# A graph layer's hidden matmuls, one step later and behind another group

## The chip, the cores and the metric

The kernel runs on one NeuronCore of one Trainium2 chip. The metric is device time in microseconds (us), from the runs' own clock; a profiled execution gives, beside its time, a span from its first to its last instruction and the trace that the rows below come from. Engines are called TensorE (PE in the rows; PEld is its weight load), VectorE (DVE), ScalarE (ACT), GpSimd (POOL) and SyncE (SP, which issues most loads).

## The reference

6250 nodes with 128 values each, 106250 edges with 96 values each, sorted by the node they point to:

```
sums   = segment_sum(edge_attr, col, 6250)
cnt    = segment_sum(ones, col, 6250)
e_aggr = sums / max(cnt, 1)
h = concat([x, e_aggr, u[batch]], axis=1) @ W1 + b1     # 6250 x 256
h = relu((h - mean(h)) * rsqrt(var(h) + eps) * gamma + beta)
out = layernorm(x + h @ W2 + b2)
```

`mean` and `var` run over all nodes, so no node's second layer can start before the last node's first layer is there. All numbers are 32-bit floats.

## The kernel before, in words

**Groups.** Edges come in groups of 512, 128 partitions by 4. A group's edges all point into a window of 40 nodes. TensorE sums them: a 0/1 matrix ("one-hot", edge against node of the window) is multiplied with the edge rows, eight matmuls a group, into one of five PSUM banks (`seg`, order in `BANKS`, line 41). VectorE adds the window to the running sums `acc` at an address that depends on the data (`add_group`, line 916); the addresses are loaded into registers four to five at a time (`bases`, `READ_AT`, line 40). Row 96 of `acc` holds the counts. A group may use a bank once the add of its earlier user is done.

**Steps and blocks.** 17 groups are a step; there are 12 steps and 4 groups more. After step b and the first five groups of step b+1, the sums of the 512 nodes of block b are complete. The first layer of that block ("hidden layer", 256 x 512 outputs) is computed in step b+1, between the groups:

- ScalarE's `dense` (line 491) takes the means of the x block (`mean_x`, as soon as `x_blk` has landed), then copies the counts to `cnt_rows` once the add of group 4 is done, then empties the two PSUM banks `ps_h` of the hidden layer into `hT` (`hidden_out`).
- VectorE's `block_inverse` (line 884) turns the counts to `inv_rows` in three parts, behind groups 8, 9 and 10 (`AT_INVERSE`): transpose, maximum and reciprocal, transpose back. The third part waits until the previous block's `hT` is written.
- GpSimd's `block_means` (line 426) multiplies sums by inverses into `meanT`.
- TensorE's `hidden` (line 641), behind group 14 (`AT_HIDDEN`), has two matmuls with the x columns `xT` (L633) and, once `meanT` is there, two more with `meanT` into the same banks (L638).
- VectorE's `block_statistics`, behind group 16, takes mean and variance of `hT`.

VectorE also makes the one-hots of 13 of the 17 groups, in batches (`MAKE_AT`, line 37); GpSimd makes the other four, behind group 15.

**Loads.** SyncE's `next_step` (line 324) reloads the edge ring in four parts (5, 4, 4 and 4 groups), each as soon as TensorE has used the part's groups; behind the third part, that is behind group 12, it issues `load_x` (256 KB), and at the step's end `load_xT` (256 KB), which waits for the hidden layer that uses the old columns. A step loads 3.9 million bytes.

**What sets the order.** Each engine runs its own program in order; the order is written by hand, and semaphores join the engines. Step 0 is written out (it also prepares constants); TensorE, ScalarE and SyncE run the other steps as a loop, VectorE and GpSimd have them written out. Behind the loop TensorE leaves an if/else, then treats the last full block and the 106 nodes left (lines 713 to 735), keeps itself busy (`warm_up`), and the second layer follows for all blocks.

Of the kernel before, what the change touches and what calls it, by code (L numbers as in the profile page):

```python
# [9 lines left out]
P = 128  # L10
# [4 lines left out]
W = 40  # L15
# [13 lines left out]
AT_INVERSE, AT_HIDDEN, AT_STATISTICS = (8, 9, 10), 14, 16  # L29
# [6 lines left out]
MAKE_FIRST = {-1: [(0, 1)], 0: [(0, 2)], 4: [(0, 4)], 5: [(1, 0)], 14: [(1, 1), (1, 2)]}  # L36
MAKE_AT = {3: [(0, 4)], 6: [(1, 0)], 14: [(1, 1), (1, 2)]}
# [11 lines left out]
assert MARGIN <= AT_INVERSE[0] and AT_INVERSE[-1] < AT_HIDDEN < AT_STATISTICS  # L49
# [46 lines left out]
def gnn_kernel(nc, x, xt, dst_rows, dst_cols, edge, u, w1, b1, gamma, beta, w2, b2, lowest, out):  # L96
# [4 lines left out]
    with ExitStack() as ctx:  # L101
# [186 lines left out]
        def _(sp):  # L288
# [35 lines left out]
            def next_step(b, x_too, last):  # L324
# [10 lines left out]
                if x_too and not last:  # L335
                    load_xT(b)

            fl = on_flag(sp)
            with sp.If(fl == 0):
                next_step(0, False, False)  # L340
                load_last_x()
                with sp.Fori(1, NB - 1) as b:
                    next_step(b, True, False)
                next_step(NB - 1, True, True)
# [116 lines left out]
        def _(act):  # L461
# [29 lines left out]
            def dense(d, fast=False):  # L491
# [9 lines left out]
                ins.then_inc(s_rowsc, 1)  # L501
                for j in range(2):
                    hidden_out(2 * d + j + 1, j, ps_h[j][:, :], ds(d * NPB, NPB))
# [4 lines left out]
            with act.If(fl == 0):  # L508
                with act.Fori(0, NB - 1) as d:
                    dense(d, fast=True)  # L510
            with act.Else():

                act.wait_ge(z_fill, 1)
                with act.Fori(0, NB - 1) as d:
                    dense(d)
# [5 lines left out]
            mean_x(x_last[0:LAST_N, :].unsqueeze(1), x_mean_last[0:LAST_N, :], x_junk[:, Q:Q + 1, :])  # L521
            act.wait_ge(s_mT, 1)
# [3 lines left out]
            for j in range(2):  # L526
                hidden_out(2 * d + j + 3, j, ps_h[j][:, :], slice(d * NPB, NB * NPB))
# [39 lines left out]
        def _(pe):  # L567
            def warm_up(n):

                for _ in range(n):  # L570
                    pe.matmul(ps_h[0][:, :], warm[:, 0:P], warm[:, :], start=True, stop=True)
# [58 lines left out]
            def hidden_x(d, j, rows):  # L630

                pe.wait_ge(s_hs, 2 * d + j + 1)
                pe.matmul(ps_h[j][:, :], w1x[:, j * P:(j + 1) * P], rows, start=True, stop=False)  # L633

            def hidden_e(d, j):

                pe.wait_ge(s_mTs, d + 1)
                pe.matmul(ps_h[j][:, :], w1e[:, j * P:(j + 1) * P], meanT[:, :], start=False,  # L638
                          stop=True).then_inc(s_h, 1)

            def hidden(d):
# [3 lines left out]
                for j in range(2):  # L645
                    hidden_x(d, j, xT[:, :])
                for j in range(2):
                    hidden_e(d, j)
# [7 lines left out]
            def step(b, dense):  # L656
# [446 lines left out]
```

## Time and profile before

| what | value |
|---|---|
| median of 3 runs | 224.34 us (224.01 to 225.7) |
| profiled execution: time | 224.18 us |
| profiled execution: span | 222.3 us |
| TensorE busy | 195.1 us, 88% of the span |
| VectorE busy | 131.2 us, 59% |
| GpSimd busy | 107.9 us, 49% |
| ScalarE busy | 81.0 us, 36% |
| chain of waits by line, largest | TensorE L605 31%, GpSimd L430 11%, TensorE L638 10% |

The time is 1.9 us more than the span, which is what lies around the first and last instruction. Busy shares are averages over stages: start, loop, the stretch behind it, second layer. The chain of waits is followed back from the last instruction, at each step to what released it; "issue" in it is time in which an engine waited for nothing that the profile shows. In a timeline row the bracket tells how long the engine was idle before and who is taken to have ended it.

### The profile page before, as it was taken

How to read it: one execution, taken by the hardware profiler on the slowest of the kernel's cores; microseconds unless marked ns; L12 is line 12 of the kernel's file. 1: busy time of each engine (PE TensorE's matmuls, PEld its weight loads, DVE VectorE, ACT ScalarE, POOL GpSimd, SP SyncE). 2: the span in 40 equal slices, each digit the busy share in tenths (PEclk: the TensorE clock that was granted, in tenths of full speed). 3: DMA queues.
4: the chain of work that ended last, by engine and by line, in shares of the span. 5: the costliest groups of instructions: out<-in, count | busy, mean ns of one | idle time of the engine just before them, and what ended most of it. 6: DMA issues, size and time to landing. Idle time of an engine off the chain costs nothing.

```text
span 222.3 us, 9747 instructions
## 1 busy us (share of the span) xinstructions
PE 195.1 (88%) x3679; PEld 150.2 (68%) x3679; DVE 131.2 (59%) x477; ACT 81.0 (36%) x224; POOL 107.9 (49%) x85
## 2 busy tenths in 40 slices
PE   6897699989998998989989899898999499899960
PEld 1586685949668495784948759395784454798960
DVE  2875474755746577374764747567471326578783
ACT  2000232505243150433404343151433214899961
POOL 8550904737445394544837447384453500035451
PEclk9999999999999999999999999999999959999996
DMA  5999997995959869597895959959690000013323
GB/s 123 355 341 377 364 317 266 312 365 173 382 189 372 314 214 374 176 389 254 275 368 181 379 202 338 356 175 376 186 326 29 10 3 0 0 70 123 141 107 139
DMA packets 34115, 52.50 MB, mean 236 GB/s; under 512 B 1742, under 2 KB 29256, under 8 KB 34096
## 3 DMA queue, kind: packets, MB, share of 16 engines
q1 hardware_dynamic: 33222, 51.72, 67.6%
q10 hardware_dynamic: 874, 0.55, 0.9%
q8 instruction: 8, 0.13, 0.2%
q14 instruction: 11, 0.09, 0.1%
HBM read 49.07 MB, written 3.20 MB: 235 GB/s over the span
## 4 chain that ended last, share of the span: by engine, by line
PE 51%; DVE 13%; issue 11%; POOL 11%; ACT 5%; DVEq 3%; ACTq 0%; POOLq 0%
PE seg L605 31%; POOL meanT L430 11%; PE ps_h L638 10%; PE seg L748 6%; DVE inv_rows L898 4%; DVE acc L921 3%; ACT cnt_rows L500 2%; ACT ring L538 2%; PE ps_h L633 2%; DVE stats L904 1%; DVEq L911 1%; DVEq L921 1%; DVE onehot L800 1%; DVE ring L1052 1%; ACT ring L546 1%
## 5 line engine op out<-in xcount | busy, mean ns | idle before, releaser
L605 PEld LDWEIGHTS seg<-onehot,ring 128*64 128x64 f32 (+1 forms) x3328 | 102.7, 126 | 22.7 <-issue 11.6
L605 PE MATMUL seg<-onehot,ring 128*33 128x66 f32 (+1 forms) x3328 | 108.8, 225 | 10.1 <-DVE acc L921 7.0
L921 DVE TENSOR_TENSOR acc<-acc,seg 97x40 f32 x208 | 39.5, 190 | 62.2 <-PE seg L605 46.4
L489 ACT ACTIVATE hT<-ps_h,hb 128x512 f32 (+1 forms) x24 | 16.5, 688 | 70.8 <-PE ps_h L638 70.8
L430 POOL TENSOR_TENSOR meanT<-acc,inv_rows 96x512 f32<-96x512 f32 x11 | 23.4, 2125 | 34.5 <-DVE inv_rows L898 34.5
L416 POOL TENSOR_TENSOR onehot<-iota,dloc 128x640 f32<-128x640 f32 x12 | 15.1, 1262 | 38.4 <-PE seg L605 35.5
L800 DVE TENSOR_TENSOR onehot<-ps_ft,dloc 128x640 f32<-128x640 f32 (+1 forms) x48 | 32.3, 692 | 1.5 <-issue 1.5
L500 ACT ACTIVATE cnt_rows<-acc 1x512 f32 x33 | 20.7, 628 | 24.4 <-DVE acc L921 24.1
L638 PE MATMUL ps_h<-meanT,w1e 96*128 96x512 f32 x48 | 23.8, 617 | 3.2 <-POOL meanT L430 3.2
L454 POOL TENSOR_TENSOR xc<-y,yrs 128x512 f32 (+1 forms) x11 | 11.4, 1039 | 29.3 <-DVE yrs L1060 29.3
L748 PE MATMUL seg<-w2c,ring 128*128 128x128 f32 (+1 forms) x196 | 24.3, 280 | 0.9 <-DVE ring L1041 0.7
L748 PEld LDWEIGHTS seg<-w2c,ring 128*128 128x128 f32 (+1 forms) x196 | 22.6, 191 | 2.8 <-issue 2.7
L482 ACT ACTIVATE x_junk<-x_blk 128x128 f32<-128x128 f32 x48 | 14.2, 298 | 25.4 <-DVE hb L851 21.8
L418 POOL TENSOR_SCALAR onehot<-onehot 128x640 f32<-128x640 f32 x12 | 21.7, 1810 | 1.1
L633 PE MATMUL ps_h<-xT,w1x 128*128 128x512 f32 x44 | 21.8, 618 | 0.0
L638 PEld LDWEIGHTS ps_h<-meanT,w1e 96*128 96x128 f32 x48 | 8.3, 192 | 18.0 <-POOL meanT L430 12.3
L538 ACT ACTIVATE ring<-hT,bn_t,bn_s 128x512 f32 (+2 forms) x25 | 18.0, 774 | 0.9 <-DVE bn_t L1034 0.8
L904 DVE BATCH_NORM_STATS2 stats<-hT 128x6 f32<-128x512 f32 (+1 forms) x26 | 15.9, 648 | 3.3 <-ACT hT L489 3.2
L406 POOL TENSOR_TENSOR xc<-x_mid,b2c 128x512 f32<-128x512 f32 (+1 forms) x13 | 15.8, 1216 | 1.0
L404 POOL TENSOR_TENSOR x_mid<-x_blk,x_mean 128x512 f32<-128x512 f32 x12 | 12.5, 1040 | 4.4 <-ACT x_junk L482 4.4
L1048 DVE TENSOR_TENSOR y<-seg,xc 128x512 f32<-128x512 f32 (+1 forms) x13 | 8.6, 658 | 7.1 <-PE seg L748 7.0
L633 PEld LDWEIGHTS ps_h<-xT,w1x 128*128 128x128 f32 x44 | 7.5, 189 | 6.0 <-issue 5.3
(99 smaller groups left out, 112.2 us busy)
## 6 DMA issues: line engine op xcount, KB each, us to landing
ring<-in_edge SPq DMA_DIRECT2D x37, 776.0 KB, 6.2
ring<-in_edge SPq DMA_DIRECT2D x12, 970.0 KB, 6.0
x_blk<-in_x SPq DMA_DIRECT2D x12, 256.0 KB, 6.4
out<-xc SPq DMA_DIRECT2D x12, 256.0 KB, 2.1
xT<-in_xt SPq DMA_DIRECT2D x11, 256.0 KB, 4.5
D<-in_dst_rows SPq DMA_DIRECT2D x1, 416.0 KB
dcols<-in_dst_cols SPq DMA_DIRECT2D x1, 374.0 KB, 7.7
xT_end<-in_xt SPq DMA_DIRECT2D x1, 309.0 KB
```

The source lines that it names most:

```text
L418: pool.tensor_scalar(dest, dest, 0.0, None, ALU.is_equal).then_inc(s_ohp, 1)
L430: pool.tensor_tensor(meanT[:, :].rearrange("f (q p) -> f q p", q=Q), acc[0:F, ds(d * NPB, NPB)].rearrange("f (p q) -> f q p", q=Q), inv_ro ...
L489: act.activation(hT[:, j, at], src, ACT.Identity, bias=hb[:, j:j + 1]).then_inc(s_hs, 1)
L500: ins = act.activation(cnt_rows[k:k + 1, :], acc[CNT:R, ds(d * NPB, NPB)], ACT.Identity)
L538: act.activation(rT[buf][:, j, 0:n * q], hT[:, j, ds(b * NPB, n * q)], ACT.Relu, bias=bn_t[:, j:j + 1], scale=bn_s[:, j:j + 1]).then_inc(s ...
L605: ins = pe.matmul(seg[BANKS[j]][a:z, 0:WM], ring_s[j][s][:, a:z], streamed, start=s == 0, stop=s == SLOTS - 1)
L633: pe.matmul(ps_h[j][:, :], w1x[:, j * P:(j + 1) * P], rows, start=True, stop=False)
L638: pe.matmul(ps_h[j][:, :], w1e[:, j * P:(j + 1) * P], meanT[:, :], start=False, stop=True).then_inc(s_h, 1)
L748: ins = pe.matmul(seg[buf][0:n, k * DX:(k + 1) * DX], rT[buf][:, j, k * n:(k + 1) * n], w2c[:, j, :], start=j == 0, stop=j == 1)
L800: dve.tensor_tensor(dest, nodes, where, ALU.is_equal).then_inc(s_oh, z - a)
L904: dve.bn_stats(stats[:, j, slot, :].rearrange("p b k -> p (b k)"), hT[:, j, at]).then_inc(s_st, 1)
L921: ins = dve.tensor_tensor(window, window, seg[BANKS[j]][0:R, 0:W], ALU.add)
```

## The change

The hidden layer of a block is computed one step later, and behind group 9 (`AT_VISIT`): in step b, TensorE has `hidden(b - 2)`. `meanT` of block b-1 is still made in step b, so it is now made behind the hidden layer of block b-2 and used in the next step. VectorE does all three parts of `block_inverse` behind group 9 too, with the one-hot batches of the next step's groups 0 to 7 between them; the batch of groups 8 to 11 is behind group 13; the two statistics are behind groups 12 and 15. Step 1 has no hidden layer, so TensorE's step 1 and SyncE's are written out ahead of the loop; the hidden layer of block 10 comes behind the loop. ScalarE empties the banks of block d-1 behind the counts of block d. `load_xT` moves from a step's end to behind `load_x` and loads the columns of block b-1. In `add_group` the address is computed ahead of the two waits. A new table `READ_AT` stands above the old one of the same name.

```
-AT_INVERSE, AT_HIDDEN, AT_STATISTICS = (8, 9, 10), 14, 16
+AT_VISIT, AT_STATISTICS = 9, (12, 15)
-MAKE_FIRST = {-1: [(0, 1)], 0: [(0, 2)], 4: [(0, 4)], 5: [(1, 0)], 14: [(1, 1), (1, 2)]}
-MAKE_AT = {3: [(0, 4)], 6: [(1, 0)], 14: [(1, 1), (1, 2)]}
+MAKE_FIRST = {-1: [(0, 1)], 0: [(0, 2)], 4: [(0, 4)], 9: [(1, 0), (1, 1)], 13: [(1, 2)]}
+MAKE_AT = {2: [(0, 4)], 9: [(1, 0), (1, 1)], 13: [(1, 2)]}
+READ_AT = {2: (0, 4, 10), 9: (0, 10, 17), 13: (1, 0, 4)}
 POOLS = 3
 OWN = GPB - 4
 READ_AT = {1: (0, 4, 8), 6: (0, 8, 12), 9: (0, 12, 17), 14: (1, 0, 4)}
...
                         load_x(b)
-                if x_too and not last:
-                    load_xT(b)
+                    if xT_too and k == 2:
+                        load_xT(b - 1)
...
             with act.If(fl == 0):
-                with act.Fori(0, NB - 1) as d:
-                    dense(d, fast=True)
+                mean_and_counts(0, fast=True)
+                with act.Fori(1, NB - 1) as d:
+                    mean_and_counts(d, fast=True)
+                    hidden_block(d - 1)
...
-                    if j == AT_HIDDEN:
-                        hidden(b - 1)
+                    if visit and j == AT_VISIT:
+                        hidden(b - 2)
             with pe.If(fl == 0):
-                step(0, False)
-                with pe.Fori(1, NB) as b:
-                    step(b, True)
+                step(0, False, False)
+                step(1, True, False)
+                with pe.Fori(2, NB) as b:
+                    step(b, True, True)
...
             d = NB - 1
+            pe.wait_ge(s_hbs, 1)
+            pe.wait_ge(s_xT, 16 * d)
+            for j in range(2):
+                hidden_x(d - 1, j, xT[:, :], ps_h[j])
             pe.wait_ge(s_final, 1)
...
-            hidden_x(d, 0, xT_end[:, 0:NPB])
+            for j in range(2):
+                hidden_e(d - 1, j, ps_h[j])
...
-                    dve.wait_ge(s_hs, 2 * d + 2)
+                    if not isinstance(d, int) or d:
+                        dve.wait_ge(s_mTs, d)
...
             def add_group(b, j, at, final=False):
+                window = acc[:, ds(at, W)]
+                dve.lower_ap(window)
                 dve.wait_ge(s_acc, b * GPB + j + GPB)
                 dve.wait_ge(s_seg, b * GPB + j + 1)
-                window = acc[:, ds(at, W)]
...
-                    if dense and j in AT_INVERSE:
-                        block_inverse(b - 1, AT_INVERSE.index(j))
-                    if dense and j == AT_STATISTICS:
-                        block_statistics(b - 1, 0)
-                        block_statistics(b - 1, 1)
+                    if dense and j == AT_VISIT:
+                        block_inverse(b - 1, 2)
+                    if b >= 2 and j in AT_STATISTICS:
+                        block_statistics(b - 2, AT_STATISTICS.index(j))
```

What the compiled programs show of it at three places. TensorE, in the loop, around the hidden layer: before, it follows the last matmul of group 14 (bank `seg1`) and group 15 (`seg3`) comes behind it.

```order
L605 MATMUL seg1<-onehot,ring 33x66
L644 ISA [waits s_hbs]
L632 ISA [waits s_xT]
L633 MATMUL ps_h0<-xT,w1x 128x512 [waits s_hs]
L632 REGISTER_ALU
L633 MATMUL ps_h1<-xT,w1x 128x512 [waits s_hs]
L638 MATMUL ps_h0<-meanT,w1e 128x512 [waits s_mTs]
L638 MATMUL ps_h1<-meanT,w1e 128x512 [waits s_mTs]
L601 REGISTER_ALU [waits s_ohp]
L605 MATMUL seg3<-onehot,ring 64x66 [waits s_acc]
L605 MATMUL seg3<-onehot,ring 33x66
```

TensorE at the hidden layer in the loop of the changed kernel, with group 9 (`seg0`) ahead of it and group 10 (`seg1`) behind:

```order
L615 MATMUL seg0<-onehot,ring 33x66
L654 ISA [waits s_hbs]
L642 ISA [waits s_xT]
L643 MATMUL ps_h0<-xT,w1x 128x512 [waits s_hs]
L642 REGISTER_ALU
L643 MATMUL ps_h1<-xT,w1x 128x512 [waits s_hs]
L647 REGISTER_ALU
L648 MATMUL ps_h0<-meanT,w1e 128x512 [waits s_mTs]
L648 MATMUL ps_h1<-meanT,w1e 128x512 [waits s_mTs]
L610 REGISTER_ALU
L611 REGISTER_ALU [waits s_oh]
L615 MATMUL seg1<-onehot,ring 64x66 [waits s_acc]
```

The same eight rows have moved up by five groups; since the step number in the waits is one block lower, they ask for a `meanT` (`s_mTs`) and columns (`s_xT`) of the block before.

VectorE in a step of the loop, before, from the counts' transpose to the add of group 11 (`seg4`); an `ISA` row sets an address, `TENSOR_LOAD` fetches the next ones:

```order
L889 STREAM_TRANSPOSE cntT<-cnt_rows 96x512 [waits s_rowsc]
L921 ISA [waits s_seg,s_acc]
L921 TENSOR_TENSOR acc<-acc,seg0 97x40
L892 TENSOR_SCALAR cntT_1<-cntT 96x16 [waits s_cntT]
L894 RECIPROCAL cntT_inv<-cntT_1 96x16 [waits s_cnt1]
L911 TENSOR_LOAD base_row
L921 ISA [waits s_seg,s_acc]
L921 TENSOR_TENSOR acc<-acc,seg1 97x40
L898 STREAM_TRANSPOSE inv_rows<-cntT_inv 96x512 [waits s_hs,s_invT]
L921 ISA [waits s_seg,s_acc]
L921 TENSOR_TENSOR acc<-acc,seg4 97x40
```

VectorE in a step of the changed kernel, from the add of group 9 (`seg0`) on:

```order
L940 ISA
L943 TENSOR_TENSOR acc<-acc,seg0 97x40 [waits s_seg,s_acc]
L909 STREAM_TRANSPOSE cntT<-cnt_rows 96x512 [waits s_rowsc]
L912 TENSOR_SCALAR cntT_1<-cntT 96x16 [waits s_cntT]
L914 RECIPROCAL cntT_inv<-cntT_1 96x16 [waits s_cnt1]
L820 TENSOR_TENSOR onehot<-ps_ft,dloc 128x4x160 x2
L919 STREAM_TRANSPOSE inv_rows<-cntT_inv 96x512 [waits s_mTs,s_invT]
L932 TENSOR_LOAD base_row
L940 ISA
L943 TENSOR_TENSOR acc<-acc,seg1 97x40 [waits s_seg,s_acc]
L940 ISA
L943 TENSOR_TENSOR acc<-acc,seg4 97x40 [waits s_seg,s_acc]
```

The three parts are now together, two one-hot batches stand ahead of the transpose back, which waits for `s_mTs` and no longer for `s_hs`; the waits of an add have moved from the `ISA` row to the add itself.

TensorE behind the loop, before: transposes of the last sums, then the last full block (`ps_h0`, `ps_h1`) with the small ones between.

```order
L717 MATMUL seg4<-ident,acc 128x97 [waits s_final]
L717 MATMUL seg4<-ident,acc 128x97 x3
L718 MATMUL seg4<-ident,acc 106x97
L633 MATMUL ps_h0<-xT_end,w1x 128x512 [waits s_hs]
L723 MATMUL ps_ft<-ident,mean_nm 96x128 [waits s_mean]
L723 MATMUL ps_ft<-ident,mean_nm 96x128 x3
L727 MATMUL seg2<-ident,mean_last 96x106 [waits s_mean]
L633 MATMUL ps_h1<-xT_end,w1x 128x512 [waits s_hs]
L732 MATMUL seg0<-meanT_last,w1e 128x106 [waits s_mTls]
L732 MATMUL seg1<-meanT_last,w1e 128x106
L638 MATMUL ps_h0<-meanT,w1e 128x512 [waits s_mTs]
L638 MATMUL ps_h1<-meanT,w1e 128x512 [waits s_mTs]
```

TensorE behind the loop of the changed kernel, its first twelve rows:

```order
L643 MATMUL ps_h0<-xT,w1x 128x512 [waits s_hs,s_xT,s_hbs]
L643 MATMUL ps_h1<-xT,w1x 128x512 [waits s_hs]
L732 MATMUL seg4<-ident,acc 128x97 [waits s_final]
L732 MATMUL seg4<-ident,acc 128x97 x3
L733 MATMUL seg4<-ident,acc 106x97
L648 MATMUL ps_h0<-meanT,w1e 128x512 [waits s_mTs]
L648 MATMUL ps_h1<-meanT,w1e 128x512 [waits s_mTs]
L739 MATMUL ps_ft<-ident,mean_nm 96x128 [waits s_mean]
L739 MATMUL ps_ft<-ident,mean_nm 96x128 x3
L743 MATMUL seg2<-ident,mean_last 96x106 [waits s_mean]
L745 MATMUL seg3<-xT_end,w1x 128x512 [waits s_xl]
L748 MATMUL ps_h0<-xT_end,w1x 128x512 [waits s_hs]
```

Block 10's two x matmuls now stand ahead of the transposes and its two e matmuls behind them; the last full block's x matmuls come later and use `seg3` and `ps_h0`.

## Rows read from the trace of the kernel before

**Rows 1.** Chain of waits, whole span: start, us, engine, tile, line; first, tenth, eleventh L638

```profile
35.01 1.99 PE ps_h L638 x4
...
155.82 1.98 PE ps_h L638 x4
...
169.12 1.98 PE ps_h L638 x4
```

**Rows 2.** Chain of waits, one round of the loop, its links ahead of L638

```profile
112.47 0.71 DVE inv_rows L898
113.32 2.14 POOL meanT L430
```

**Rows 3.** Timeline, TensorE, one round: start, us, engine, line, operation [idle before, releaser]

```profile
104.10 8.03 PE L605 MATMUL seg<-onehot,ring 128*64 128x66 f32 x256
...
112.61 0.68 PE L605 MATMUL seg<-onehot,ring 128*64 128x66 f32 x16 [0.49 <-DVE acc L921]
...
113.22 1.99 PE L633 MATMUL ps_h<-xT,w1x 128*128 128x512 f32 x4
...
115.51 1.99 PE L638 MATMUL ps_h<-meanT,w1e 96*128 96x512 f32 x4 [0.30 <-POOL meanT L430]
...
117.42 1.15 PE L605 MATMUL seg<-onehot,ring 128*64 128x66 f32 x32
```

**Rows 4.** Timeline, VectorE, the same round

```profile
107.66 0.53 DVE L921 TENSOR_TENSOR acc<-acc,seg 97x40 f32 x2 [0.38 <-DVE acc L921]
...
110.60 0.71 DVE L889 STREAM_TRANSPOSE cntT<-cnt_rows 96x512 f32<-96x512 f32 x1 [0.26 <-ACT cnt_rows L500]
...
111.34 0.17 DVE L892 TENSOR_SCALAR cntT<-cntT 96x16 f32<-96x16 f32 x1
111.55 0.25 DVE L894 RECIPROCAL cntT_inv<-cntT 96x16 f32<-96x16 f32 x1
...
112.36 0.20 DVE L921 TENSOR_TENSOR acc<-acc,seg 97x40 f32 x1 [0.57 <-PE seg L605]
...
113.10 1.14 DVE L921 TENSOR_TENSOR acc<-acc,seg 97x40 f32 x4
...
114.16 1.55 DVE L800 TENSOR_TENSOR onehot<-ps_ft,dloc 128x640 f32<-128x640 f32 x2
```

**Rows 5.** x block: timeline, its landings, one slice (PE, PEld, DVE, ACT, POOL, PEclk, DMA, GB/s)

```profile
108.66 1.91 ACT L500 ACTIVATE cnt_rows<-acc 1x512 f32 x3 [2.19 <-DVE acc L921]
...
112.21 0.36 SPq L306 DMA_DIRECT2D x_blk<-in_x  x1
...
118.65 0.31 ACT L482 ACTIVATE x_junk<-x_blk 128x128 f32<-128x128 f32 x1 [0.33 <-DMA x_blk<-in_x]
...
DMA to landing us min/median/max: 2.5/6.4/13.6
...
113.75:114.50 0.75, 0.75 (x3) 0.38 (x2) 0.62 (x3) 0.00 (x0) 0.75 (x1) 1.00 1.23 379
```

**Rows 6.** Timeline, TensorE, steps 0 and 1

```profile
19.57 0.56 PE L605 MATMUL seg<-onehot,ring 128*64 128x66 f32 x12 [1.37 <-issue]
...
23.89 1.38 PE L605 MATMUL seg<-onehot,ring 128*64 128x66 f32 x40 [0.92 <-DVE acc L921]
...
26.25 3.69 PE L605 MATMUL seg<-onehot,ring 128*64 128x66 f32 x120 [0.98 <-issue]
...
30.34 2.50 PE L605 MATMUL seg<-onehot,ring 128*64 128x66 f32 x80 [0.39 <-DVE acc L921]
```

**Rows 7.** Timeline, TensorE, behind the loop, and a slice that shows its clock

```profile
177.65 0.92 PE L717 MATMUL seg<-ident,acc 97*128 97x97 f32 x4 [2.69 <-issue]
...
178.53 1.96 PE L633 MATMUL ps_h<-xT_end,w1x 128*128 128x512 f32 x2
...
183.88 1.93 PE L638 MATMUL ps_h<-meanT,w1e 96*128 96x512 f32 x4
...
183.50:184.00 0.50, 0.50 (x4) 0.50 (x4) 0.00 (x0) 0.31 (x1) 0.00 (x0) 0.57 0.00 0
```

More of the change, by code:

```diff
@@ L322, in load_last_x, with next_step @@
                 sp.dma_start(x_last[0:LAST_N, :], x[NB * NPB:N, :]).then_inc(s_xl, 16)
-            def next_step(b, x_too, last):
+            def next_step(b, x_too, xT_too, last):
                 for k, (a, z) in enumerate(PARTS):
@@ L501, in dense, with hidden_block @@
                 ins.then_inc(s_rowsc, 1)
+            def hidden_block(d):
                 for j in range(2):
@@ L525, in _ @@
                 hidden_out(2 * d + j + 1, j, seg[j][:, 0:LAST_N], slice(NB * NPB, N))
-            for j in range(2):
-                hidden_out(2 * d + j + 3, j, ps_h[j][:, :], slice(d * NPB, NB * NPB))
+            for j, bank in enumerate((seg[3], ps_h[0])):
+                hidden_out(2 * d + j + 3, j, bank[:, :], slice(d * NPB, NB * NPB))
             act.wait_ge(s_mv, 2)
@@ L567, in _, with warm_up @@
         def _(pe):
-            def warm_up(n):
+            def warm_up(n, bank=ps_h[0]):
                 for _ in range(n):
-                    pe.matmul(ps_h[0][:, :], warm[:, 0:P], warm[:, :], start=True, stop=True)
+                    pe.matmul(bank[:, :], warm[:, 0:P], warm[:, :], start=True, stop=True)
             def sum_group(ps, rows, onehots, done):
@@ L628, in hidden_of_u, with hidden_x, hidden_e @@
                 ins.then_inc(s_hb, 1)
-            def hidden_x(d, j, rows):
+            def hidden_x(d, j, rows, bank):
                 pe.wait_ge(s_hs, 2 * d + j + 1)
-                pe.matmul(ps_h[j][:, :], w1x[:, j * P:(j + 1) * P], rows, start=True, stop=False)
-            def hidden_e(d, j):
+                pe.matmul(bank[:, :], w1x[:, j * P:(j + 1) * P], rows, start=True, stop=False)
+            def hidden_e(d, j, bank):
                 pe.wait_ge(s_mTs, d + 1)
-                pe.matmul(ps_h[j][:, :], w1e[:, j * P:(j + 1) * P], meanT[:, :], start=False,
+                pe.matmul(bank[:, :], w1e[:, j * P:(j + 1) * P], meanT[:, :], start=False,
                           stop=True).then_inc(s_h, 1)
@@ L706, in _ @@
                         slow_group(k * NG + STEP_GROUPS + j, ring_s[j])
-                with pe.Fori(0, NB - 1) as d:
+                with pe.Fori(0, NB - 2) as d:
                     hidden(d)
@@ L727, in _ @@
             pe.transpose(seg[2][0:F, 0:LAST_N], mean_last[0:LAST_N, :], ident[0:LAST_N, 0:LAST_N]).then_inc(s_mTl, 1)
-            hidden_x(d, 1, xT_end[:, 0:NPB])
+            pe.wait_ge(s_xl, 32)
+            pe.matmul(seg[3][:, :], w1x[:, 0:P], xT_end[:, 0:NPB], start=True, stop=False)
+            pe.wait_ge(s_hs, 2 * d + 1)
+            pe.matmul(ps_h[0][:, :], w1x[:, P:2 * P], xT_end[:, 0:NPB], start=True, stop=False)
             pe.wait_ge(s_mTls, 1)
@@ L733, in _ @@
                           stop=True).then_inc(s_h, 1)
-            for j in range(2):
-                hidden_e(d, j)
+            hidden_e(d, 0, seg[3])
+            hidden_e(d, 1, ps_h[0])
             pe.wait_ge(s_hs, 2 * d + 5)
-            warm_up(18)
+            warm_up(18, ps_ft)
             def second(b, buf, n, q):
@@ L994, in _ @@
                 dve.memset(spare[:, 2:3], 0.0).then_inc(z_fill, 1)
-                with dve.Fori(0, NB - 1) as d:
+                for part in range(3):
+                    block_inverse(0, part)
+                block_statistics(0, 0)
+                block_statistics(0, 1)
+                with dve.Fori(1, NB - 2) as d:
                     for part in range(3):
@@ L999, in _ @@
                     block_statistics(d, 1)
+                for part in range(3):
+                    block_inverse(NB - 2, part)
                 dve.memset(spare[:, 3:4], 0.0).then_inc(s_final, 1)
```

31 lines of the change are left out of this document (20 added, 11 removed).

## The prediction

> **What bounds the kernel now.** I read the chain of waits first, and in it one block's work as it repeats. The hidden layer's second pair of matmuls (L638) starts at 35.01 for the first block, at 155.82 for the tenth and at 169.12 for the eleventh [rows 1]: nine periods of 13.42 us, and a last one of 13.30. Each round the chain runs VectorE's `inv_rows` (0.71 us), GpSimd's `meanT` (2.14 us), TensorE's L638, and round again [rows 2]. So the block mean is asked for in the step in which it is made, and its making lies bare.
>
> Then TensorE's timeline over one round [rows 3]: 256 weight-and-matmul pieces, 16 groups, in 8.03 us, so 0.502 us a group; 0.49 us idle behind VectorE; group 14, 0.61 us up to the next matmul; two matmuls of the x part, 1.99 us; 0.30 us idle behind GpSimd; two of the e part, 115.51 to 117.42, 1.91 us. Of 13.3 us only about 0.8 are idle. The stretch that the chain gives to TensorE in a round is not TensorE's alone: the group-14 wait is for VectorE's add of group 10, and that add was late (0.57 us idle ahead of it) because a load of addresses stood in VectorE's queue behind the reciprocal [rows 4]. VectorE lags four groups behind and TensorE runs out of banks.
>
> **The change, part by part.**
>
> *The loop.* The hidden layer of block b-2 now stands in step b behind group 9. Its `meanT` was made in the step before, its x columns were loaded a step earlier, and its two banks were emptied a step earlier, so I see no wait left in front of it. TensorE's own work for a step is 17 x 0.502 + 0.11 (what a group loses ahead of a wide matmul: 0.61 less 0.50) + 1.99 + 1.91 = 12.54 us [rows 3]. Nine such periods against nine of 13.42: **-7.9 us**.
>
> Whether that holds depends on who is late next. VectorE: the stretch beside the hidden layer is transpose 0.71, maximum 0.21 from start to start, reciprocal 0.25, two one-hot batches 1.55, transpose back 0.70: 3.4 us [rows 2, 4] beside 3.9 us of matmuls and group 10's 0.5. Outside it stand 17 adds, two statistics, two one-hot batches, three address loads. An add behind an add now starts every 0.31 us (four in 1.14) [rows 4]. With the address ahead of the wait I take the 0.21 us that reciprocal stands behind maximum as the kind of gap left, plus 0.03: 0.24. If the hoisting gives nothing it stays 0.31. Counted in order, from the add of group 10 to that of group 9 of the next step, I get 6.5 us at 0.24 and 7.7 at 0.31, with 0.27 extra for each bare address load (0.38 idle less 0.11 [rows 4]). 6.5 + 3.4 = 9.9 us, or 11.1, both under 12.54. So VectorE keeps up either way and the hoisting is worth 0 in the sum. GpSimd: `meanT` starts when ScalarE has emptied the banks and takes 2.1 us; its one-hots, queued behind it, could start at group 15, 3.0 us behind the hidden layer, and are needed a whole step later: 0. The new table of address loads is overwritten a few lines below by the old one, so loads stay behind groups 1, 6, 9 and 14: 0.
>
> *The x block, the one thing the change leaves in place that moves under it.* SyncE still issues it behind group 12. Before, 4 us of hidden layer lay between that issue and the add of group 4 that ScalarE's count rows wait for; now they lie ahead of it. ScalarE must see the block land, take its means (four pairs, 1.3 us), then make the count rows (1.91 us) [rows 5], before VectorE's 3.4 us can begin, and group 14 of the next step needs the add of group 10 (0.3). That gives a second bound: period = landing (from the end of group 12) + 1.3 + 1.9 + 3.4 + 0.3 - 0.5 for group 13 = landing + 6.4. It decides from a landing of 6.1 us. In the trace group 12 ends at 104.10 + 15 x 0.502 = 111.63, the issue is at 112.21 and ScalarE starts on the block at 118.65: 7.0 us [rows 3, 5]. That is with the edge parts of a whole round queued ahead. The shortest landing of such a load is 2.5 us from its issue [rows 5], 1.8 of it fixed if 262 KB move at the 379 GB/s of a full slice. In the new order part 2 (795 KB) and the block go first, after 4 us in which SyncE issues nothing, and a step's 3.9 MB take 10.3 us of 12.54 at that rate, so the queue should be empty: 1.8 + 1057 KB / 379 GB/s = 4.6 us. Ends 4.6 and 7.0; I take 5, as the backlog that made 7.0 has drained. The loop then stays at 12.54.
>
> *The step that goes out of the loop.* Block 10's hidden layer moves behind the loop. Its round cost 13.30, of which 17 groups are 8.53: **-4.8 us**.
>
> *The start.* Step 1 is now written out without a hidden layer. VectorE's 3.4 us then have nothing beside them: its add of group 10 comes 3.7 us behind group 9, TensorE has banks for four groups (2.0 us) and stalls 1.7. The stalls before in that step, 0.39 [rows 6] and 0.3, go: -0.7. In step 0 two one-hot batches move ahead of the vectors' copy that TensorE's constant needs: +0.3. The new straight code also has to be fetched. In step 0, also straight, TensorE stood 1.37 us in the middle of a group, and 0.98 us in the loop's first pass, with "issue" as the only releaser; the 0.92 us ahead of the loop, laid to an add that was long done, I read as the branch into it [rows 6]. The two of the loop happen again, one step later; one more, 1.2 us, comes with step 1. The Trainium skill (Runtime: NRT & Kernel Launch, "Instruction fetch mechanics") says that sequential fetch mostly hides the crossing into the next block of code; by that these 1.2 us would be 0 and the time 216.7. The trace speaks against it here, so the row stands. Sum +1.7 - 0.7 + 0.3 + 1.2 = **+2.5 us**, bounds 0 (stall covered by the fetch gap, no gap more) and +4 (two gaps of 1.37 more).
>
> *The tail.* After the loop TensorE stands 2.69 us at "issue" and its clock falls to half; it is back at full in the slice 183.50 to 184.00, 6.2 us after the work began at 177.65 [rows 7]. In between TensorE is the chain: the first of the last L638 pair ends near 184.85, 7.2 us behind 177.65. A wide matmul at half clock takes 1.96 us in the record, 1.75 from start to start. Now in order: two x matmuls of block 10 at half (3.5), transposes (0.9), one e matmul at half (1.8), then at full the second (1.0), transposes (0.5), two x matmuls of block 11 (2.0), the small ones (0.4), the first e matmul (1.0): 11.1. **+3.9 us**. If the clock did not fall: 8.3, +1.1. If it stayed down to the end: 15.0, +7.8. I take the row's 6.2. ScalarE's and VectorE's added work for block 10 lies beside this.
>
> **Sum**: -7.9 - 4.8 + 2.5 + 3.9 = -6.3. The profiled execution took 224.18 (0.16 under the median of the runs shown): **217.9 us**.
>
> **Rivals.** With period P the time is 224.18 + 9 x (P - 13.42) + 1.6.
>
> *The x block lands late (slower).* If the block still lands 7.0 us behind group 12, P is 13.4 and the time 225.6; each 0.1 us more adds 0.9, and from 7.1 it is over 1% slower. For it: the median landing is 6.4 us, and edge parts share its queue [rows 5]. The Trainium skill (DMA: Bandwidth & Descriptors, "Queues, rings and completion order") says a load's semaphore arrives only behind every earlier write of the same engines. The trace agrees: 2.5 us alone, 6.4 behind parts. Against it: the 4 us without issues. 0.10.
>
> *A loop that stalls in part.* Landing of 6.5, or adds that TensorE waits for: P = 12.9 and 221.1; the tail at half clock throughout gives 221.8. 0.17.
>
> *A cheap tail or start.* The clock stays up, or code is fetched in time: 2.5 to 3 less, 215. 0.18.
>
> *It does not do what it says.* The compiled order does show the moved matmuls and the addresses ahead of the waits, so only the table is dead; if a dependence I missed (`inv_rows` on `meanT`, the x columns) puts the old wait back, P is 13.42 and the time 225.8. 0.05.
>
> My forecast has 0.50. The range 213.5 to 223.5 reaches from both cheap ends together to the half-clock tail and a partly stalled loop. Under 1% (2.2 us) a measurement of this kernel does not tell from no change. Faster 0.77: forecast, the cheap case, and most of the part-stalled one (under 222.1); within 1%: 0.14; slower 0.09.
>
> **What will show it.** Right: L638's starts every 12.5 us; no idle time ahead of the hidden matmuls; TensorE in step 1 idle 1.5 to 2 us behind VectorE; in the tail some 11 us from the gap's end to the first e matmul's end. Wrong: `cntT` idle behind ScalarE's count rows, those behind the x block, and group 14 behind the add of group 10, which would be the late block; or TensorE waiting for adds with VectorE busy throughout.

## The result, and the profile after

The changed kernel takes 212.54 us (median of 4 runs, 211.09 to 214.0) against 224.18 us (4 runs, 223.34 to 225.7): ratio 0.9474, interval 0.9391 to 0.9557. The profiled execution took 211.09, 13.1 less than the one before; the forecast was 6.3 less. The direction was right, the size was about half of what came, and the time lies under the low end of the range. The medians lie 11.6 us apart; what follows splits the 13.1 us of the two profiled executions, of which the changed kernel's is the shortest of its four. Some executions fall in a slower state: the times in this document are medians of all executions, and the ratios compare only the fast ones.

The span is 209.3 us. The page of the changed kernel, from its fourth part, the chain of waits (share of the span by engine):

```profile
PE 73%; issue 8%; DVE 5%; ACT 3%; DMA 3%; DVEq 1%; SPq 0%; ACTq 0%
```

GpSimd, 11% of the chain by `meanT` alone before, is gone from it. The chain is now mostly TensorE, and next to it "issue", time in which an engine waited for nothing that the profile shows.

TensorE's timeline (start, us, line, operation, and in brackets the idle time before with its releaser), from step 1 to the second round of the loop, and a steady round, the answer to [rows 3] and [rows 6]:

```profile
30.46 3.78 PE L615 MATMUL seg<-onehot,ring 128*33 128x66 f32 x122 [2.01 <-issue]
35.42 3.77 PE L615 MATMUL seg<-onehot,ring 128*64 128x66 f32 x121 [1.17 <-issue]
40.91 0.88 PE L615 MATMUL seg<-onehot,ring 128*33 128x66 f32 x22 [1.72 <-issue]
41.72 1.98 PE L643 MATMUL ps_h<-xT,w1x 128*128 128x512 f32 x4
43.54 1.88 PE L648 MATMUL ps_h<-meanT,w1e 96*128 96x512 f32 x4
45.35 8.52 PE L615 MATMUL seg<-onehot,ring 128*64 128x66 f32 x272
54.46 1.98 PE L643 MATMUL ps_h<-xT,w1x 128*128 128x512 f32 x4 [0.59 <-DMA xT<-in_xt]
...
82.18 8.30 PE L615 MATMUL seg<-onehot,ring 128*64 128x66 f32 x272
90.41 1.98 PE L643 MATMUL ps_h<-xT,w1x 128*128 128x512 f32 x4
92.23 1.88 PE L648 MATMUL ps_h<-meanT,w1e 96*128 96x512 f32 x4
94.04 8.30 PE L615 MATMUL seg<-onehot,ring 128*64 128x66 f32 x272
...
151.75 1.88 PE L648 MATMUL ps_h<-meanT,w1e 96*128 96x512 f32 x4
```

A steady round is 94.04 - 82.18 = 11.86 us and holds no bracket: 17 groups in 8.23 (90.41 - 82.18, the loop's branch in it), the x pair 1.82, the e pair 1.81. Note that the row of groups says 8.30 and would end at 90.48, behind the start of the next row at 90.41: a row's end is modelled, a start is recorded.

Behind the loop, the answer to [rows 7]; first the timeline, then two slices (us, TensorE busy, granted clock, DMA share, GB/s), then two pieces of the chain, the gap and block 11's first e matmul:

```profile
162.50 3.20 PE L643 MATMUL ps_h<-xT,w1x 128*128 128x512 f32 x4 [2.96 <-issue]
```

```profile
163.10:166.50 3.40, 3.40 (x10) 0.50 0.00 0
166.50:171.90 5.40, 5.40 (x21) 1.00 0.00 0
```

```profile
159.54 2.96 issue
...
171.00 0.89 PE seg L648 x2
```

The same two places before, which were not among the rows, with the chain first and TensorE's timeline second:

```profile
174.96 2.69 issue
...
184.07 0.89 PE ps_h L638 x2
```

```profile
36.93 1.15 PE L605 MATMUL seg<-onehot,ring 128*64 128x66 f32 x32
```

With these marks the 13.0 us between the two spans (222.3 and 209.3) can be split. Up to the end of the first hidden layer the changed kernel has done 12 groups more than the one before, and behind the tenth it has 12 fewer; 12 groups at 8.23 / 17 are 5.8 us, which the third column sets off.

| stretch | before, after | change | forecast |
|---|---|---|---|
| start to the end of the first e pair | 36.93, 45.35 | +8.4 - 5.8 = +2.6 | +2.5 |
| from there to the start of the tenth e pair | 118.89, 106.40 | -12.5 | -7.9 |
| from there to the gap behind the loop | 19.14, 7.79 | -11.35 + 5.8 = -5.5 | -4.8 |
| gap, and up to the end of block 11's first e matmul | 10.00, 12.35 | +2.35 | +3.9 |
| the rest | 37.3, 37.4 | +0.1 | 0 |

What waits now, over the span (engine, line, releaser: us in all, times, longest):

```profile
ACT x_junk L484 <- DMA x_blk<-in_x: 70.3, 11, 10.6
DVE cntT L909 <- ACT cnt_rows L502: 15.1, 9, 2.7
PE seg L615 <- issue: 6.2, 4, 2.0
PE ps_h L643 <- issue: 3.0, 1, 3.0
```

ScalarE waits for the x block in every round, VectorE behind ScalarE in most of them, and TensorE in no steady round. The sums look alarming, and in the steady rounds they cost nothing: the slack has moved to ScalarE and VectorE.

### The profile page after: what moved, and what is told of

Same layout as the page of the kernel before. It is cut to its first block, busy times and chain, and to the rows that moved or that the text cites. A ratio compares the mean times of both kernels' runs of the same rounds, so it can differ in the third digit from the quotient of the medians.

```text
span 209.3 us, 9708 instructions
## 1 busy us (share of the span) xinstructions
PE 187.2 (89%) x3679; PEld 148.8 (71%) x3679; DVE 131.3 (63%) x477; ACT 80.9 (39%) x224; POOL 107.8 (52%) x85
## 4 chain that ended last, share of the span: by engine, by line
PE 73%; issue 8%; DVE 5%; ACT 3%; DMA 3%; DVEq 1%; SPq 0%; ACTq 0%
PE seg L615 43%; PE ps_h L643 11%; PE ps_h L648 9%; PE seg L768 7%; DMA xT<-in_xt 3%; ACT ring L548 2%; DVE ring L1084 1%; ACT ring L556 1%; DVE stats L925 1%; DVE dloc L802 1%; PE seg L648 0%; DVE y L1080 0%; PE seg L745 0%; PE ps_h L748 0%; DVEq L285 0%
## 5 line engine op out<-in xcount | busy, mean ns | idle before, releaser
L615 PEld LDWEIGHTS seg<-onehot,ring 128*33 128x33 f32 (+1 forms) x3328 | 101.3, 125 | 16.9 <-issue 15.1
L615 PE MATMUL seg<-onehot,ring 128*33 128x66 f32 (+1 forms) x3328 | 105.3, 224 | 7.1 <-issue 6.2
L820 DVE TENSOR_TENSOR onehot<-ps_ft,dloc 128x640 f32<-128x640 f32 (+1 forms) x48 | 31.6, 677 | 1.7 <-issue 1.7
L643 PE MATMUL ps_h<-xT,w1x 128*128 128x512 f32 x44 | 23.0, 648 | 3.6 <-issue 3.0
L491 ACT ACTIVATE hT<-ps_h,hb 128x512 f32 (+1 forms) x23 | 15.8, 688 | 21.9 <-PE ps_h L648 21.9
L406 POOL TENSOR_TENSOR x_mid<-x_blk,x_mean 128x512 f32<-128x512 f32 x12 | 12.5, 1039 | 19.9 <-ACT x_junk L484 19.9
L648 PE MATMUL ps_h<-meanT,w1e 96*128 96x512 f32 x46 | 21.8, 595 | 0.0
L502 ACT ACTIVATE cnt_rows<-acc 1x512 f32 (+1 forms) x33 | 20.7, 627 | 1.7 <-DVE acc L943 1.2
L418 POOL TENSOR_TENSOR onehot<-iota,dloc 128x640 f32<-128x640 f32 x12 | 15.1, 1262 | 10.2 <-PE seg L615 7.2
L925 DVE BATCH_NORM_STATS2 stats<-hT 128x6 f32<-128x512 f32 (+1 forms) x26 | 16.9, 653 | 2.5 <-ACT hT L491 2.3
L909 DVE STREAM_TRANSPOSE cntT<-cnt_rows 96x512 f32<-96x512 f32 x11 | 7.8, 706 | 15.1 <-ACT cnt_rows L502 15.1
L648 PEld LDWEIGHTS ps_h<-meanT,w1e 96*128 96x128 f32 x46 | 8.8, 194 | 10.6 <-issue 10.6
```

The costliest lines, as they stand in the source:

```text
L491: act.activation(hT[:, j, at], src, ACT.Identity, bias=hb[:, j:j + 1]).then_inc(s_hs, 1)
L502: ins = act.activation(cnt_rows[k:k + 1, :], acc[CNT:R, ds(d * NPB, NPB)], ACT.Identity)
L615: ins = pe.matmul(seg[BANKS[j]][a:z, 0:WM], ring_s[j][s][:, a:z], streamed, start=s == 0, stop=s == SLOTS - 1)
L643: pe.matmul(bank[:, :], w1x[:, j * P:(j + 1) * P], rows, start=True, stop=False)
L648: pe.matmul(bank[:, :], w1e[:, j * P:(j + 1) * P], meanT[:, :], start=False, stop=True).then_inc(s_h, 1)
L820: dve.tensor_tensor(dest, nodes, where, ALU.is_equal).then_inc(s_oh, z - a)
```

## Experiments

Each ratio is to the kernel before, run beside it on the same chip.

**Addresses ahead of waits, alone.** The kernel before, with nothing changed but `add_group`:

```
             def add_group(b, j, at, final=False):
+                window = acc[:, ds(at, W)]
+                dve.lower_ap(window)
                 dve.wait_ge(s_acc, b * GPB + j + GPB)
                 dve.wait_ge(s_seg, b * GPB + j + 1)
-                window = acc[:, ds(at, W)]
```

> The kernel before, with the address of an add computed ahead of its two waits and nothing else changed. Theory of the prediction (hoisting is worth 0): 224 us, within 1%. Rival: in the kernel before VectorE's adds stand in the chain from the hidden layer's end to inv_rows, some ten of them one behind another; if each starts 0.07 us sooner, a round loses 0.4 to 0.75 us, 11 rounds 4 to 8: 216 to 220 us.

220.4 us, ratio 0.9857 (0.9796 to 0.9917). The rival was right that the addresses are worth something here; the time lies just above its 216 to 220. TensorE's timeline, one round:

```profile
102.39 7.83 PE L605 MATMUL seg<-onehot,ring 128*64 128x66 f32 x256
110.58 0.68 PE L605 MATMUL seg<-onehot,ring 128*64 128x66 f32 x16 [0.36 <-DVE acc L922]
```

From the start of group 15 to that of the next group 14 it is 8.19 us, where [rows 3] have 8.51. The merged row itself shrank from 8.03 to 7.83 though its 256 matmuls are the same: the 8.03 held a wait inside it, at group 13, which uses the bank of group 9. VectorE's timeline of before shows why the bank came late: the add of group 9, the row below, stands right behind the counts' transpose that began at 110.60 [rows 4].

```profile
111.24 0.15 DVE L921 TENSOR_TENSOR acc<-acc,seg 97x40 f32 x1
```

From x pair to x pair the mean of the nine rounds is 13.07 us against 13.42, so 3.2 us come from the loop. 1.5 more in the profiled execution come from the tail, whose work between the gap and the last hidden layer took 5.8 us instead of 7.3: the granted clock was at half for 3.2 us of it, where [rows 7] have 6.2. No line of this edit explains that.

**The change without it.**

```
-                window = acc[:, ds(at, W)]
-                dve.lower_ap(window)
                 dve.wait_ge(s_acc, b * GPB + j + GPB)
                 dve.wait_ge(s_seg, b * GPB + j + 1)
+                window = acc[:, ds(at, W)]
```

> The changed kernel with the address computed behind the waits again. Theory (TensorE's own work bounds the loop, VectorE has slack): the round stays at 11.86 us and the time at 212.5, at most 1 us more from the start. Rival (the hoisting carries what the prediction missed, 5 us): 217 us or more, with TensorE idle ahead of groups behind VectorE's adds.

213.59 us, 0.9507 (0.9432 to 0.9583), not told apart from the change's 0.9474; its steady rounds are 11.86 us, to the hundredth those of the change. It has more rounds that are longer: from the second x pair to the tenth the mean is 12.02 us against 11.93. In the new order VectorE has slack, so of the 0.35 us a round that the addresses were worth before at most 0.1 is left. Its first hidden layer took 5.3 us instead of 3.6 (42.40 to 47.72), because the granted clock fell to half there for some 3.4 us, behind a gap of 1.99 us at "issue".

**One step later, but at the old places.** The hidden layer of block b-2 behind group 14, and VectorE's inverse, one-hots and statistics where they were before; addresses ahead of the waits:

```
-AT_VISIT, AT_STATISTICS = 9, (12, 15)
+AT_INVERSE, AT_VISIT, AT_STATISTICS = (8, 9, 10), 14, 16
...
-MAKE_AT = {2: [(0, 4)], 9: [(1, 0), (1, 1)], 13: [(1, 2)]}
+MAKE_AT = {3: [(0, 4)], 6: [(1, 0)], 14: [(1, 1), (1, 2)]}
...
```

> The changed kernel with the hidden layer still one step later and the addresses hoisted, but behind group 14, and VectorE's transposes, one-hots and statistics where the kernel before had them. Theory (the lag alone takes the wait for meanT away, and VectorE catches up through five banks): a round of 11.9 to 12.4 us, 213 to 217 us. Rival (the place is what counts: VectorE's work behind groups 8 to 10 has no cover and TensorE still stalls at groups 13 and 14 by 0.9 us a round as before): a round of about 12.8, 221 us.

217.18 us, 0.9698 (0.9637 to 0.9758), between the two expectations, as is the mean round of 12.62 us. TensorE's timeline:

```profile
106.93 0.68 PE L615 MATMUL seg<-onehot,ring 128*64 128x66 f32 x16 [0.52 <-DVE acc L943]
107.54 1.98 PE L643 MATMUL ps_h<-xT,w1x 128*128 128x512 f32 x4
109.36 1.88 PE L648 MATMUL ps_h<-meanT,w1e 96*128 96x512 f32 x4
```

The wait ahead of the e pair is gone (1.82 from pair to pair, 2.29 in [rows 3]), the one at group 14 stays. So the mean round falls in three steps: 13.42, 13.07 with the addresses, 12.62 with the step's delay, 12.02 with the new places. The last, 0.60 us, is the largest. In the new places VectorE's large work lies beside TensorE's wide matmuls, and the wait at group 14 is gone; no run moves VectorE's pieces one by one, so which of them counts is not shown.

**The x block later.** Its issue behind group 16 instead of 12:

```
-                    if x_too and k == 2:
-                        load_x(b)
                     if xT_too and k == 2:
                         load_xT(b - 1)
+                    if x_too and k == 3:
+                        load_x(b)
```

> The changed kernel with the load of the x block behind the ring's part 3 instead of behind part 2. Theory (second bound of the round: landing of the x block behind group 12 plus 6.5 us): the block lands some 7 to 7.4 us behind group 12 instead of 5.0, the round becomes 13.5 to 13.9 us and the time 227 to 231. Rival (VectorE's slack and the five banks take it up): 212.5 us, same.

230.44 us, 1.0279 (1.0198 to 1.0361): slower than before. The mean round is 13.84, in the range expected by the second bound, and the waits, then the timeline, show it as the prediction had named it: `cntT` behind the count rows, those behind the block, and the group behind the add.

```profile
DVE cntT L909 <- ACT cnt_rows L502: 35.5, 10, 4.6
PE seg L615 <- DVE acc L943: 16.7, 11, 2.7
```

```profile
90.41 2.08 PE L615 MATMUL seg<-onehot,ring 128*64 128x66 f32 x64
94.21 6.47 PE L615 MATMUL seg<-onehot,ring 128*64 128x66 f32 x208 [1.73 <-DVE acc L943]
```

Four groups behind the hidden layer TensorE stands, for want of the add that frees a bank. The chain is the one named, but the expected landing was wrong: in this round group 12 ends near 91.86 (90.41 and three groups of 8.23 / 17), and ScalarE begins on the block at 101.50, so 9.6 us behind it and not 7 to 7.4. The stall at group 14 now stands between group 12 and the issue behind group 16, so the two waits feed each other.

**The x block earlier.** `if x_too and k == 1`, so behind group 8:

> The x block is issued behind part 1 (group 8) instead of part 2 (group 12), some 1.9 us earlier; all else as in the changed kernel. Theory (TensorE's own work is the round): VectorE's waits of 1.4 to 2.7 us for the count rows shrink or go, the round stays at 11.9 and the time at 211 to 214. Rival (the count rows hold TensorE now and then, as in the two or three rounds of 12.1 to 12.7): the mean round falls from 12.0 to 11.9 or 11.8 and the time to 209 to 211.

210.2 us, 0.9388 (0.9331 to 0.9445). The steady rounds stay at 11.86, as the theory has it, but the time falls to where the rival put it: the first two rounds are 12.24 and 11.86 instead of 12.74 and 12.21. The 0.59 us for the x columns at 54.46 are gone; their load is now issued 5.8 us behind the x block's (47.80, 42.04) and not 0.6 us behind it (48.37, 47.73). The interval overlaps the change's own, so a gain of 1 to 2 us is seen in the trace and not settled by the times.

**More work for TensorE.** If its own work is the round, whatever is added to it must arrive whole. First one matmul more ahead of the hidden layer, on ones:

```
                     if visit and j == AT_VISIT:
+                        pe.wait_ge(s_hs, 2 * b - 3)
+                        warm_up(1)
                         hidden(b - 2)
```

> One wide matmul more in each of the nine rounds, on ones, into the bank that the hidden layer's first matmul then overwrites; all else as in the changed kernel. Theory (TensorE's own work is the round, 11.86 us, and nothing else holds it): the round becomes 11.86 + 0.91 = 12.8 and the time 220 to 221.5. Rival (the x block's chain holds the round at 11.4 to 11.9 and TensorE is only just not idle): the matmul takes the place of slack, the round is 11.9 to 12.3 and the time 213 to 216.5.

The round became 11.98 and the profiled execution took 213.03 (the four lie between 210.49 and 216.53): the numbers of the rival, and yet no test, as the price was wrong by a factor of four. A matmul of bf16 ones takes 0.23 us from start to start, not the 0.91 of a wide one on 32-bit floats. So the hidden layer's first x matmul, done twice:

```
                     if visit and j == AT_VISIT:
+                        pe.wait_ge(s_xT, 16 * b - 16)
+                        pe.wait_ge(s_hs, 2 * b - 3)
+                        pe.matmul(ps_h[0][:, :], w1x[:, 0:P], xT[:, :], start=True, stop=True)
                         hidden(b - 2)
```

> The matmul added in e10_one_more is on ones in a short type and took 0.23 us from start to start, of which the round kept 0.12 (11.86 to 11.98): too little to tell the theories apart. Here the added one is the hidden layer's own first x matmul, computed twice in each of the nine rounds, 0.91 us. Theory (TensorE's own work is the round): the round becomes 12.7 to 12.8, all of it added, and the time 219.5 to 221.5. Rival (another chain holds the round near 11.9 to 12.0 and TensorE has slack under it): the round is 12.0 to 12.4 and the time 213.5 to 217.

221.23 us, 0.9862 (0.9791 to 0.9933), a steady round of 12.72. The timeline (L684 is the added matmul):

```profile
69.98 1.12 PE L684 MATMUL ps_h<-xT,w1x 128*128 128x512 f32 x2
70.94 1.88 PE L643 MATMUL ps_h<-xT,w1x 128*128 128x512 f32 x4
72.66 1.88 PE L648 MATMUL ps_h<-meanT,w1e 96*128 96x512 f32 x4
...
82.70 1.12 PE L684 MATMUL ps_h<-xT,w1x 128*128 128x512 f32 x2
```

The added one takes 0.96, and the x pair behind it 1.72 instead of 1.82, because the 0.1 us that the first wide matmul behind the groups loses now falls to the added one: 0.86 more, and the round rose by 0.86. Nothing was absorbed: in the changed kernel TensorE's own work is the round, and this also explains the 0.12 of the small matmul (0.23 less 0.1). From the first to the tenth hidden layer it is 6.7 us more: nine times 0.86 is 7.7, less 1.0, since the change lost more in its long rounds. The rest of the 11.3 us between the two profiled executions lies in the start, 3.4 (1.9 of it the first added matmul), and behind the tenth hidden layer, 1.2.

**All steps written out.** To see what code costs TensorE that it runs for the first time:

```
-                with pe.Fori(2, NB) as b:
-                    step(b, True, True)
+                for b in range(2, NB):
+                    step(b, True, True)
```

> The changed kernel with all of TensorE's steps written out, no loop. Theory (code that TensorE meets for the first time costs a gap of 1.2 to 2 us every 8 to 10 groups, as in steps 0 to 2): some 16 gaps more, round of 14 to 15 us, 230 to 240 us. 
Ratio 1.0122 (1.0001 to 1.0242), the four executions between 225.84 and 229.96 us: the gain of the whole change is gone. The theory has the direction, at somewhat too large a size. The trace is of an execution of 229.78 us. TensorE's waits, and the instruction queue (packets, MB, share) here and in the change:

```profile
PE seg L615 <- issue: 18.1, 11, 2.7
PE ps_h L643 <- issue: 5.0, 4, 2.8
```

```profile
q8 instruction: 31, 0.51, 1.0%
```

```profile
q8 instruction: 10, 0.16, 0.3%
```

The same matmuls without a loop bring 15 stalls with no releaser, up to 2.8 us, 23.1 in all, where the change has 5 and 9.2 (the one behind the loop is in both); and 21 packets more, of 16 KB each. In the changed kernel's step 1 a stall stands behind every 121 or 122 matmuls, with as many weight loads, some 243 instructions. That TensorE waits there for its code is inferred from these counts and from the loop's steady rounds, which have no such stall; the profile names no releaser. Not every packet brings a stall: 21 packets more came with 10 stalls more. The Trainium skill (Runtime: NRT & Kernel Launch, "Instruction fetch mechanics") has blocks of 256 instructions and 16 KB, which agrees with the packets' size and, with a dozen other instructions between the matmuls, with the distance of the stalls. It calls the cost of crossing from one block to the next mostly hidden; these traces don't agree with that for TensorE, where a stall is 1.5 us on the mean.

**The loop from step 1.** Step 1 is not written out; the loop begins one step earlier and branches over the hidden layer there (three semaphores get an offset so that no wait is on a negative number):

```
-                step(1, True, False)
-                with pe.Fori(2, NB) as b:
+                with pe.Fori(1, NB) as b:
                     step(b, True, True)
...
                     if visit and j == AT_VISIT:
-                        hidden(b - 2)
+                        with pe.If(b > 1):
+                            hidden(b - 2)
```

> TensorE's step 1 is no longer written out: its loop begins at step 1 and branches over the hidden layer there (three semaphores count from a small offset, so that no wait is on a negative number). Theory (the straight code of step 1 has to be fetched, and its idle time at issue is that): the changed kernel's gaps of 2.01, 1.17 and 1.72 us ahead of and in steps 1 and 2 become one or two, the first hidden layer begins 1 to 2.5 us earlier, and the branch in each round costs 0 to 0.2: 210 to 213. Rival (the gaps lie where VectorE's 3.4 us are uncovered, and the code is no matter): the same idle time shows in step 1, now behind VectorE's adds, and the ten branches come on top: 213 to 215.

207.67 us, 0.9265 (0.921 to 0.9319), under both ranges. TensorE's timeline of steps 1 and 2:

```profile
25.96 3.69 PE L615 MATMUL seg<-onehot,ring 128*64 128x66 f32 x120 [0.56 <-issue]
30.96 2.08 PE L615 MATMUL seg<-onehot,ring 128*64 128x66 f32 x64 [1.32 <-DVE acc L945]
33.23 6.55 PE L615 MATMUL seg<-onehot,ring 128*64 128x66 f32 x208 [0.19 <-DVE acc L945]
39.71 1.98 PE L643 MATMUL ps_h<-xT,w1x 128*128 128x512 f32 x4
```

The hidden layer begins 2.0 us earlier than in the change (39.71, 41.72), and the round, with a branch more, is still 11.86. Both theories had a part of it: most of the idle time at "issue" is gone, and under it the stall behind VectorE comes to light, 1.5 us. Of the 3.5 us between the two profiled executions another 1.6 lie behind the loop, in a tail that stays at full clock behind a gap of 2.87 us, where the change's fell to half behind one of 2.96 (one slice); nothing shows that the edit is the reason:

```profile
160.50:168.20 7.70, 7.66 (x29) 1.00 0.01 2
```

**The jump behind the loop.** TensorE's if/else stands between the loop and the tail: it jumps over the slow path. With the two branches exchanged, so that the jump falls to the beginning:

```
-            with pe.If(fl == 0):
...
+            with pe.If(fl == 1):
...
+            with pe.Else():
                 step(0, False, False)
                 step(1, True, False)
```

> The changed kernel with TensorE's if/else turned round, so that the code behind the loop follows the loop without a branch; TensorE jumps over the slow path once, in step 0. Theory (the 2.96 us of issue behind the loop are the branch over the other path's code, and the clock falls in them): the gap goes, the tail's first matmuls run at full clock, 4 us less, of which step 0 takes back 0.5 to 1: 209 to 209.5 us. Rival (the idle time is no branch but the wait for the last sums, or the jump in step 0 costs as much): 211.5 to 212.5 us.

210.74 us, 0.9397 (0.9327 to 0.9467), between the two ranges expected. The timeline of step 0, and that behind the loop:

```profile
18.11 6.66 PE L615 MATMUL seg<-onehot,ring 128*64 128x66 f32 x176 [6.78 <-issue]
...
163.19 0.69 PE L664 MATMUL seg<-xT_end,w1x 128*128 128x106 f32 x4
163.72 1.90 PE L643 MATMUL ps_h<-xT,w1x 128*128 128x512 f32 x4
```

The gap behind the loop is gone (163.19 to 163.72 without a bracket), and with it the half clock. One of 6.78 us stands in step 0, with the clock at half for some 3 us behind it, where the change has 1.32. The jump, not the tail's work, makes the gap. Little is gained by it: the first hidden layer begins 5.8 us later than in the change (47.48, 41.72), the nine rounds take 1.4 less, and from the tenth hidden layer to the end it is 54.6 us instead of 59.4, so the two profiled executions differ by 0.4 us.

**Block 10's hidden layer ahead of the jump.** It goes behind the last groups, inside the branch:

```
+                hidden(NB - 2)
                 pe.wait_ge(s_acc, NB * GPB + 2 + GPB)
                 last_hidden_x()
...
-            pe.wait_ge(s_hbs, 1)
-            pe.wait_ge(s_xT, 16 * d)
-            for j in range(2):
-                hidden_x(d - 1, j, xT[:, :], ps_h[j])
```

> The changed kernel with block 10's whole hidden layer ahead of the branch, behind the last groups, instead of around the transposes behind it. Theory (the tail is TensorE's chain, and there the pair costs 3.0 + 1.8 us at a clock that is half at first): 3.8 us more ahead of the branch, 4.8 less behind it, but the half clock then falls on the transposes and the next matmuls: between -1 and +1 of 212.5 us. Rival (the matmuls in the tail lie beside ScalarE's and VectorE's work there and cost nothing): 215 us or more.

210.08 us, 0.9299 (0.9204 to 0.9393), under both ranges expected:

```profile
161.53 1.98 PE L643 MATMUL ps_h<-xT,w1x 128*128 128x512 f32 x4
163.35 1.88 PE L648 MATMUL ps_h<-meanT,w1e 96*128 96x512 f32 x4
165.07 0.59 PE L664 MATMUL seg<-xT_end,w1x 128*128 128x106 f32 x4
165.49 0.62 PE L728 MATMUL seg<-ident,acc 97*128 97x97 f32 x4
167.25 0.64 PE L732 MATMUL ps_ft<-ident,mean_nm 128*96 128x128 f32 x4 [1.06 <-DVE mean_nm L894]
```

The same jump stands between 165.07 and 165.49, and costs nothing: 3.5 us of wide matmuls lie ahead of it. This fits a jump that is worked off while these matmuls run; no trace shows that by itself. In return the transposes wait 1.06 us for VectorE's means, which the hidden layer used to cover.

**Both.** Two of the edits that gained, the loop from step 1 and block 10 ahead of the jump:

> Block 10's hidden layer ahead of the branch behind the loop (as in e7_b10_early, 210.1), and TensorE's loop from step 1. If the two are independent, the time is 210.1 and what the loop from step 1 gave: 208 to 210.5 by the theory of code to be fetched, 210.5 to 212 by its rival.

206.14 us, 0.918 (0.9121 to 0.9238), under both ranges, and the best version here: 6.4 us under the change, of the 7.3 that the two edits gave apart.

## Why the prediction missed

**The failed step is the loop's price: TensorE's own round of 12.54 us.** It measured 11.86. The mechanism was right: in a steady round no wait is left ahead of the hidden layer, and TensorE's own work is the round. The work was over-sized in each of its terms: 17 groups with what is lost ahead of a wide matmul 8.64, measured 8.23; the x pair 1.99, measured 1.82; the e pair 1.91, measured 1.81. Waits and modelled ends had been counted into them, because durations and brackets were read from merged rows. From start to start, [rows 3] against the steady round: 17 groups 8.51 + 0.61 = 9.12, now 8.23; x pair 2.29, now 1.82; e pair 1.91, now 1.81. That is 1.46 us a round, and the brackets (0.49 and 0.30) tell of 0.79. The missing 0.67 (but for rounding, 12.54 less 11.86), nine times, is 6.0 us; with it alone the forecast is 211.9. Against it stand the first two rounds and a later one, 1.45 us over the steady ones.

**Hoisting worth 0** holds in the changed kernel within 0.1 us a round, by the run without it, and the reason given, VectorE's slack, fits; in the kernel before, where VectorE was late at group 13, the same edit was worth 3 us.

**The x block** is issued at 84.55 and ScalarE begins on it at 88.97, 5.3 us behind the end of group 12 near 83.63 (82.18 and three groups of 8.23 / 17), where the sum took 5. The second bound exists (the late x block made it decide) and lies under TensorE's round, as the sum had it, but not by much. ScalarE's and VectorE's timelines in that round:

```profile
88.97 0.31 ACT L484 ACTIVATE x_junk<-x_blk 128x128 f32<-128x128 f32 x1 [5.91 <-DMA x_blk<-in_x]
...
92.21 0.71 DVE L909 STREAM_TRANSPOSE cntT<-cnt_rows 96x512 f32<-96x512 f32 x1 [1.41 <-ACT cnt_rows L502]
...
95.36 0.62 DVE L943 TENSOR_TENSOR acc<-acc,seg 97x40 f32 x3
```

The add of group 10, the first of the three, is done near 95.6, and TensorE reaches group 14 near 96.0 (94.04 and four groups): 0.4 us are to spare. `cntT` behind the count rows, named as a sign of a late block, does show, 15.1 us; it meant nothing without its third link, a group behind the add of group 10.

**The start**, +2.6 for +2.5, is right by luck: its sum fits and its terms are wrong. No stall behind VectorE shows: stalls at "issue" of 2.01, 1.17 and 1.72 us stand there, and VectorE's 3.4 us run beneath them. Where they shrink (the loop from step 1) the predicted stall of 1.7 appears, with 1.5. The two don't add: while TensorE stands for the one, the other runs off.

**The tail**, +2.35 for +3.9: half clock lasted 3.4 us where 6.2 was taken from [rows 7], and 9.4 us lie between the gap and the first e matmul's end instead of 11.1. The term stood on a single row, and the runs here differ: 6.2 us, 3.4, 3.2 or none. **Block 10's round**, -5.5 for -4.8, has in part the same error as the loop: with 8.23 for its groups it would be -5.1.

**The range** had its low end from the tail and the start. That TensorE's round could be under 12.54 was in no case, though the rows allowed it: every merged row of [rows 3], and every stretch with a bracket in it, was an upper bound for the work.

## What to carry to other kernels

Price an engine's own work from starts, in a stretch that has no releaser in it, and treat a merged row's length and the brackets between as bounds: here the waits were nearly twice what the brackets say. An order counts by what lies beside an engine's large work: the new places were worth 0.60 us a round, the step's delay 0.45. Count code as work: with this stream of short matmuls a step written out cost some 1 to 2 us, and a jump 2.7 to 6.8, but nothing that shows where 3.5 us of long matmuls stood ahead of it.

## What the runs showed of the hardware

A jump over TensorE's slow path cost 2.7 to 3.1 us behind the loop, 6.8 in step 0, and nothing that shows behind 3.5 us of wide matmuls. The granted clock behind such a gap is not settled by the gap's length: at half for the 6.2 us of [rows 7] before (behind 2.69 us), at half for the slice of 3.4 us in the change (2.96), at half for 3.2 us with the addresses alone (2.83), at full in the loop from step 1 (2.87); what decides it stays open. A 512-column matmul on bf16 ones took 0.23 us from start to start, one on 32-bit floats 0.91, half of a pair's 1.82.
